# Routing of a graph layer: counts and ranks in three batches of tiles, products on two engines, another order of the last norms

### What is the reference?

```python
x = x + gnn(xn, ...) + mix(xn, ...)
h = layernorm(x)
logits = h @ gate_w + gate_b
top_probs, top_idx = top_k(softmax(logits), 2)
top_probs = top_probs / sum(top_probs)
dispatch = sum(one_hot(top_idx, 16) * top_probs[..., None])
hidden = silu(h @ w1[e]) * (h @ w2[e])          # for each expert e
x = x + sum_e (hidden @ w3[e]) * dispatch[:, e]
```

### What was edited?

Counts and ranks are made in three batches of tiles (0 to 5, 6 to 11, 12 to 24). The first two, with their `top2` and the low marks of tiles 0 to 5, stand inside the node update; the third stands behind it. The ranks come from matmuls that add a running count over tiles to a count within a tile, so that only the expert's offset is added once all counts are known. The low marks of all tiles are kept apart from the high marks, and those of tiles 6 to 11 are made after the last norms. Nine batches of three tiles replace the ten of five columns; the products with token numbers go to ScalarE, one instruction for each 80 columns. The norms have four buffers in place of two; the last batch of them has five tiles in place of seven, and their transposes use four banks. In the cut diff, long runs of removed lines (they are in the listing above) are left out.

```diff
-CH = 6
-CHUNKS = [(t, t + CH if t + 2 * CH <= NT else NT) for t in range(0, NT - CH, CH)]
+CHUNKS = ((0, 6), (6, 12), (12, 16), (16, 20), (20, NT))
 NB = -(-NT // 2)
-LAG = 8
-TC = 5
+XN2AT = {3: (0, 2), 4: (2, 4), 5: (4, 6), 6: (6, 8), 7: (8, 10), 8: (10, 12), 9: (12, 14), 10: (14, 18), 11: (18, 20)}
+RCUT = (0, 6, 12, NT)
+XN2B = 4
+TB = 3
+TAILB = (6, 7, 0, 1)
+RBANK = (2, 4, 4)
+TCUT = tuple(range(0, NT, TB)) + (NT,)
+NTC = len(TCUT) - 1
+ACUT = (0, 6, 12, 15, 18, 21, NT)
...
-        tok = sb("tok", [P, 2, NT])
+        tok = sb("tok", [P, NT, 2])
...
-        xt2 = [oflat[i][:, 0:D].rearrange("p (c q) -> p c q", c=DC) for i in range(2)]
+        xt2 = [oflat[i % 2][:, i // 2 * D:(i // 2 + 1) * D].rearrange("p (c q) -> p c q", c=DC) for i in range(4)]
...
-            def weigh(c, j, p):
+            def weigh(c):
+                a, b = TCUT[c], TCUT[c + 1]
                 pool.wait_ge(s_eq, c + 1)
...
+                if c == 0:
+                    pool.wait_ge(s_wts, 1)
+                if c >= 3:
+                    pool.wait_ge(s_tab, c - 2)
+                n = 2 * (b - a)
+                pool.tensor_tensor(tB[c % 3][:, 0:n, NS:2 * NS], tE[c % 2][:, 0:n, :],
+                                   wts[:, a:b, :].rearrange("p t k -> p (t k)").unsqueeze(2)
+                                   .to_broadcast([P, n, NS]), ALU.mult).then_inc(s_hotw, 1)
+            for c in range(NTC):
+                weigh(c)
...
+            for i in range(4):
+                copy_xt2(NT - 5 + i, i, TAILB[i])
+            copy_lg(NT - 5, TAILB[0])
+            copy_lg(NT - 4, TAILB[1])
+            copy_xt2(NT - 1, 0, TAILB[0])
+            copy_lg(NT - 3, TAILB[2])
+            copy_lg(NT - 2, TAILB[3])
+            copy_lg(NT - 1, TAILB[0])
             act.wait_ge(s_dif, 1)
             act.activation(exw[:, :], exw[:, :], ACT.Exp).then_inc(s_ex, 1)
+            for c in range(NTC):
+                act.wait_ge(s_eq, c + 1)
+                if c >= 3:
+                    act.wait_ge(s_tab, c - 2)
+                for i in range(2 * (TCUT[c + 1] - TCUT[c])):
+                    last = act.activation(tB[c % 3][:, i, 0:NS], tE[c % 2][:, i, :], ACT.Copy,
+                                          scale=tok[:, TCUT[c] + i // 2, i % 2:i % 2 + 1])
+                last.then_inc(s_hot, 1)
...
+                if b == NT:
+                    link(dve.tensor_scalar(ohk[:, NT - 1, :, :], ohk[:, NT - 1, :, :], valid[:, 0:1], None, ALU.mult))
+            def count(r):
+                a, b = RCUT[r], RCUT[r + 1]
+                link(dve.tensor_tensor(me[r][:, :, 1:].rearrange("p e t -> p t e"), ohk[:, a:b, 0, :], ohk[:, a:b, 1, :],
+                                       ALU.add))
+                if r == 0:
+                    link(dve.memset(me[r][:, :, 0], 0.0))
+                else:
+                    link(dve.tensor_copy(me[r][:, :, 0], cu[r - 1][:, :, RCUT[r] - RCUT[r - 1]]))
+                flat = lambda ap: ap.rearrange("p a b -> p (a b)")
+                link(dve.tensor_tensor_scan(flat(cu[r]), flat(mask[r // 2]), flat(me[r]), 0.0, ALU.mult, ALU.add))
+                dve.sem_inc(s_m12, 1)
+            def ranks(r):
+                a, b = RCUT[r], RCUT[r + 1]
+                n = b - a
+                of = ps[:, RBANK[r], D:D + NX * n].rearrange("p (e t) -> p t e", e=NX)
+                link(dve.tensor_tensor(t_b[:, a:b, :, :], ohk[:, a:b, :, :],
+                                       of.unsqueeze(2).to_broadcast([P, n, 2, NX]), ALU.mult))
+                link(dve.tensor_reduce(hsel[:, a:b, :], t_b[:, a:b, :, :], X, ALU.add))
+                dve.sem_inc(s_rk, 1)
+                link(dve.tensor_copy(rank[:, a:b, :], hsel[:, a:b, :]))
+                link(dve.tensor_scalar(slo[:, a:b, :], rank[:, a:b, :], P - 1, None, ALU.bitwise_and))
+                link(dve.tensor_scalar(shi[:, a:b, :], rank[:, a:b, :], 7, None, ALU.arith_shift_right))
+            def low_marks(c):
+                a, b = ACUT[c], ACUT[c + 1]
+                shape = [P, b - a, P]
+                for k in range(2):
+                    last = dve.tensor_tensor(tA[k][:, a:b, :], iota[:, 0:P].unsqueeze(1).to_broadcast(shape),
+                                             slo[:, a:b, k].unsqueeze(2).to_broadcast(shape), ALU.is_equal)
+                last.then_inc(s_lo, 1)
+            dve.tensor_scalar(upto, before[:, :], -1.0, None, ALU.add)
+            for m in mask:
+                link(dve.memset(m, 1.0))
+                link(dve.memset(m[:, :, 0], 0.0))
+            for v in range(NB):
+                n = min(2, NT - 2 * v)
+                x1(v, v % 2, n)
+                for t in range(*XN2AT.get(v, (0, 0))):
+                    xn2(t)
+                if v == 8:
+                    ranks(0)
+                if v == 11:
+                    ranks(1)
+                dve.wait_ge(s_x1, v + 3)
+                for k in range(n):
+                    last = stats(2 * v + k)
                 link(last)
-                for t in range(t0, end):
-                    last = moments(t)
-                link(last)
-                layer_stats(t0, end - t0)
+                for t0, end in CHUNKS:
+                    if (end - 1) // 2 == v:
+                        for t in range(t0, end):
+                            last = moments(t)
+                        link(last)
+                        layer_stats(t0, end - t0)
+                if v == 7:
+                    top2(0, 6)
+                    count(0)
+                if v == 9:
+                    low_marks(0)
+                if v == 10:
+                    top2(6, 12)
+                    count(1)
...
             for t in range(*CHUNKS[-1]):
-                xn2(t, t // 2, t % 2)
-            link(dve.memset(onerow, 1.0))
-            top2(CHUNKS[-2][0], NT)
-
+                xn2(t)
+            low_marks(1)
+            top2(12, 20)
+            top2(20, NT)
+            count(2)
             link(dve.tensor_tensor(exw[:, :], top[:, 1, :], top[:, 0, :], ALU.subtract))
             dve.sem_inc(s_dif, 1)
...
+            dve.wait_ge(s_cnt, 1)
+            link(dve.tensor_scalar(c_i[:, :], ps[:, RBANK[2], D + 13 * NX:D + 14 * NX], float(SB - 1), None, ALU.add))
+            link(dve.tensor_scalar(c_i[:, :], c_i[:, :], SB.bit_length() - 1, None, ALU.arith_shift_right))
+            link(dve.tensor_copy(c_e, c_i[:, :]))
+            link(dve.tensor_tensor_scan(cend, ones[:, 0:NX], c_e, 0.0, ALU.mult, ALU.add))
+            ranks(2)
+            link(dve.tensor_tensor(off, cend, c_e, ALU.subtract))
+            each = lambda ap: ap.rearrange("p t k e -> p (t k) e")
+            link(dve.tensor_tensor(each(t_b), each(ohk), off.unsqueeze(1).to_broadcast([P, 2 * NT, NX]), ALU.mult))
+            link(dve.tensor_reduce(hsel, t_b, X, ALU.add))
+            link(dve.scalar_tensor_tensor(hif, hsel, float(SB // P), shi, ALU.mult, ALU.add))
+            def high_marks(c):
+                if c >= 2:
+                    dve.wait_ge(s_hot, c - 1)
+                    dve.wait_ge(s_hotw, c - 1)
+                a, b = TCUT[c], TCUT[c + 1]
+                shape = [P, 2 * (b - a), NS]
+                dve.tensor_tensor(tE[c % 2][:, 0:2 * (b - a), :], iota[:, 0:NS].unsqueeze(1).to_broadcast(shape),
+                                  hif[:, a:b, :].rearrange("p t k -> p (t k)").unsqueeze(2).to_broadcast(shape),
+                                  ALU.is_equal).then_inc(s_eq, 1)
+            high_marks(0)
             dve.wait_ge(s_ex, 1)
             link(dve.tensor_scalar(v_a[:, 0:NT], exw[:, :], 1.0, None, ALU.add))
...
+            link(dve.reciprocal(wts[:, :, 0], v_a[:, 0:NT]))
+            link(dve.tensor_tensor(wts[:, :, 1], wts[:, :, 0], exw[:, :], ALU.mult))
+            link(dve.tensor_scalar(wts[:, NT - 1, :], wts[:, NT - 1, :], valid[:, 0:1], None, ALU.mult))
+            dve.sem_inc(s_wts, 1)
+            high_marks(1)
...
+            for c in range(2, NTC):
+                if 2 <= c - 1 < len(ACUT) - 1:
+                    low_marks(c - 1)
+                high_marks(c)
...
+            dve.wait_ge(s_tab, NTC)
             held, row = tf
-            link(dve.tensor_copy(wslot[:, :], ps[:, 2, NS:2 * NS]))
             link(dve.tensor_scalar(held, ps[:, 2, 0:NS], 1.0, None, ALU.is_ge))
             link(dve.tensor_tensor(row, ps[:, 2, 0:NS], held, ALU.subtract))
             link(dve.tensor_copy(tab[:, :], row))
+            dve.sem_inc(s_tabi, 1)
+            link(dve.tensor_copy(wslot[:, :], ps[:, 2, NS:2 * NS]))
+            dve.sem_inc(s_tabi, 1)
             link(dve.tensor_tensor(row, row, spare[:, :], ALU.subtract))
             link(dve.tensor_tensor(row, row, held, ALU.mult))
             link(dve.tensor_tensor(dest[:, :], row, spare[:, :], ALU.add))
...
+                if v == 10:
+                    pe.wait_ge(s_rk, 1)
...
+            def count(r):
+                n = RCUT[r + 1] - RCUT[r]
+                pe.wait_ge(s_m12, r + 1)
```

(184 more changed lines are left out.)

99 lines of the change are left out of this document (18 added, 81 removed).

### What does the profiler show before the change?

The page is one execution under the profiler, slowest core; times in us unless marked ns, Lnnn a source line. Parts: engine busy times, 40 slices in busy tenths (PEclk is TensorE's granted clock), DMA queues, the critical chain, the costliest instruction groups (busy, mean ns, idle before and its releaser), DMA issues.

```text
span 1152.9 us, 23532 instructions
## 1 busy us (share of the span) xinstructions
PE 1047.0 (91%) x7924; PEld 987.5 (86%) x7924; DVE 883.9 (77%) x1291; ACT 664.8 (58%) x1010; POOL 785.7 (68%) x781
## 2 busy tenths in 40 slices
PE   4895999999999999999999969983499999999992
PEld 2464899999999999999999969972499999999992
DVE  7765898899888888888898825858667777777760
ACT  2442666666666666666666534430067677677661
POOL 5877777777777777777777856401456777777752
PEclk9997999999999999999999989975899999999996
DMA  7211444444444444444454301222268988888854
GB/s 241 75 46 32 133 138 143 147 141 143 138 142 143 145 143 142 139 142 140 145 145 141 100 2 55 94 90 75 70 188 230 238 232 228 221 239 234 229 128 129
DMA packets 115672, 165.14 MB, mean 143 GB/s; under 512 B 15377, under 2 KB 88134, under 8 KB 115526
## 3 DMA queue, kind: packets, MB, share of 16 engines
q1 hardware_dynamic: 83926, 95.11, 25.6%
q0 software_dynamic: 31104, 68.19, 23.9%
q10 hardware_dynamic: 560, 0.79, 0.2%
HBM read 145.55 MB, written 21.68 MB: 145 GB/s over the span
## 4 chain that ended last, share of the span: by engine, by line
PE 85%; DVE 4%; POOL 4%; issue 3%; SPq 1%; DMA 1%; ACT 0%; DVEq 0%; POOLq 0%; PEld 0%; ACTq 0%; PEldq 0%
PE ps L1407 24%; PE ps L1575 16%; PE ps L1418 15%; PE ps L1587 8%; PE ps L1397 8%; PE ps L1462 3%; PE ps L1339 2%; PE ps L1479 2%; PE ps L1470 2%; PE ps L1562 1%; PE ps L1493 1%; PE ps L1348 1%; PE ps L1332 1%; PE ps L1349 1%; DVE xnT L1258 1%
## 5 line engine op out<-in xcount | busy, mean ns | idle before, releaser
L1407 PE MATMUL ps<-fr 128*128 128x256 f32 x2352 | 305.3, 286 | 0.0
L1407 PEld LDWEIGHTS ps<-fr 128*128 128x128 f32 x2352 | 288.0, 191 | 0.3
L585 POOL DMA_INDIRECT big<-xn_rows,srcs x200 | 220.7, 1104 | 60.8 <-issue 60.8
L585 POOL DMA_INDIRECT hgx<-xn_rows,srcs x192 | 210.8, 1098 | 58.5 <-issue 58.5
L730 ACT ACTIVATE h1f<-ps,b 128x512 f32<-128x512 f32 x196 | 124.0, 684 | 167.7 <-PE ps L1397 167.3
L1418 PEld LDWEIGHTS ps<-oh,big 128*128 128x128 f32 x1568 | 189.8, 192 | 11.3 <-DVE big L1092 3.1
L1575 PE MATMUL ps<-fr 128*128 128x256 f32 x1536 | 192.3, 285 | 2.7 <-issue 2.7
L1575 PEld LDWEIGHTS ps<-fr 128*128 128x128 f32 x1536 | 188.8, 194 | 3.3 <-issue 3.3
L1418 PE MATMUL ps<-oh,big 128*128 128x96 f32 x1568 | 188.4, 273 | 3.0 <-DVE big L1101 3.0
L1074 DVE TENSOR_TENSOR fr<-h1f,fr 128x1024 fp32r<-128x1024 f32 x98 | 120.1, 1225 | 51.7 <-ACT fr L733 51.5
L1277 DVE TENSOR_TENSOR fr<-big,fr 128x1024 fp32r<-128x1024 f32 x96 | 117.4, 1223 | 30.3 <-ACT fr L838 30.0
(11 more groups left out here) (191 smaller groups left out, 1386.6 us busy)
## 6 DMA issues: line engine op xcount, KB each, us to landing
big<-in_w SPq DMA_DIRECT2D x128, 256.0 KB, 4.1
rbf<-in_rbf SPq DMA_DIRECT2D x98, 256.0 KB, 2.9
big<-in_w SPq DMA_DIRECT2D x32, 512.0 KB, 3.9
xn_rows<-xn SPq DMA_DIRECT2D x38, 128.0 KB, 1.7
big<-xn_rows,srcs POOLq DMA_INDIRECT x200, 3.2
out<-out_rows SPq DMA_DIRECT2D x1, 3125.0 KB, 11.8
hgx<-xn_rows,srcs POOLq DMA_INDIRECT x192, 3.1
out_rows<-x_nodes SPq DMA_DIRECT2D x3, 768.0 KB, 3.7
```

The lines of the kernel that those rows point to most:

```text
L585: pool.indirect_dma_start(hg[i % HB][:, s, :], None, xn_d[:, :], bass.IndirectOffsetOnAxis(srcs[:, col:col + 1], 0))\
L1407: last = mm(ps[:, 2 + 4 * p + s // 2, (s % 2) * D:(s % 2 + 1) * D], h1s[p][a][:, c, s * P:(s + 1) * P], W2s[b][:, c, :], start=c == 0 and ...
```

### What were the times without the change?

| what | value |
|---|---|
| median of 3 runs | 1156.8 us (1155.61 to 1158.43) |
| the profiled execution's own time | 1154.72 us |
| its span | 1152.9 us |
| PE, DVE, ACT, POOL busy | 91%, 77%, 58%, 68% |
| last node update ends, TensorE | 761.8 us |
| statistics of the last seven tiles end, VectorE | 765.8 us |
| first operation of the last `top2` | 777.39 us |
| first gather of expert rows issued by GpSimd | 828.05 us |
| first expert matmul | 835.28 us |

### What was expected?

VectorE's chain between the last node update and the first expert block was taken to set the end. Gains of 4, 7, 10 and 1 us, 22 less 3 of costs, gave 19 us: 1137 us, range 1131 to 1145.

### Faster or slower?

The edit hardly moved the run time (-0.26%).

| what | before | after |
|---|---|---|
| median of 20 runs | 1157.78 us (1154.62 to 1160.23) | 1154.99 us (1150.25 to 1157.04) |
| ratio after to before, 95% interval | | 0.9974 (0.9963 to 0.9984) |
| profiled execution, own time and span | 1154.72, 1152.9 us | 1150.25, 1148.5 us |
| first matmul of the node update | 675.37 us | 673.90 us |
| addition to `x` of pair 7, VectorE | 731.75 us | 730.76 us |

The kernel is 0.26% faster, 2.8 us by the medians, where 20 us were forecast. The stretch from the last addition to the first expert matmul (the "tail") went from 73.4 to 55.3 us, 18.1 less. The stretch between the additions of pairs 7 and 12 went from 30.1 to 44.15 us, 14.1 more.

A forecast was written before the change was run, and what follows sets the result against it.

The forecast's parts named there:

- VectorE has idle time in the node update: Node update: VectorE's new work there should mostly hide in its idle time; no cost was put on it.
- TensorE's own new work: Node update: two counts and two more transposed tiles on TensorE would cost about 2 us.
- The way to the other side that was named: Node update and batches: VectorE's additions held up, 13 us of stalls, batches still 2.4 us, slots gaining 7; 1160 us; slower 0.03.
- Norms and last top-two: After the node update: five tiles with four banks bring the last top-two's end to 778 us, 4 us less.
- Table given to GpSimd earlier: Routing behind the batches: the table goes to GpSimd ahead of four other operations, 1 us less.
- ScalarE's casts of weights: Routing: the casts now come behind ScalarE's products, perhaps a microsecond more.
- Slots: Between last top-two and batches: fewer columns in the last count, no scan, offset added once; 9 us for 16, 7 less.
- Batches of marks: Routing behind the slots: nine batches at 1.6 to 1.9 us with the start make 16 us, 10 less.

### Why was the prediction wrong?

**The main cause.** The change took 18.1 us out of the time from the last addition to `x` in the node update to the first expert matmul, and gave 14.1 us back in the node update itself, because VectorE had no room for the new work in the pairs where it was put. With the counts, ranks and low marks of the first two batches put behind the last norms, and the two top-twos left where they were, the part of the node update from pair 7's addition to pair 12's took 32.6 us in place of 44.15. It had taken 30.1 us before the change.

**The step that failed.** The prediction said that VectorE has idle time in the node update, so that its new work there should mostly hide. It put that work at nothing, gave no row for the idle time and no sum by pairs, and allowed 2 us in all for the node update, for TensorE's own new work. In the pairs in question VectorE had been busy for 23.6 of 30.1 us; 9.4 us of work came on top of 6.5 us of idle time. And the work came in a burst: 13.3 us of it in pair 7, whose matmuls take 7.1 us. TensorE waited 6.5 us for the first count and 2.1 us for the second; in all it was idle for 8.5 us where it had been idle for 0.2. The count matmuls took 2.2 us, so TensorE's own new work was sized rightly. The other matmuls took 3.6 us more, at a granted clock of 0.50 for 4.8 us behind the first wait and of 0.66 over the last 7 us. These sum to 14.1 us.

**What the cost is not.** It is not the counts' waits alone. With the first count one pair later, TensorE waited 4.5 us for the addition of pair 8 instead, and the part from pair 7 to pair 12 shrank by 2.5 us only. Putting the first top-two ahead of the layer statistics cut it by 4.2 us. With both counts later and the first top-two and the low marks moved to other pairs, it came to 37.05 us, and the kernel to 1148.8 us. So order and burst were worth up to 7 us; a little of that is 1.4 us of rank work that this kernel does behind the last norms. In it, too, TensorE waited 2.2 us for a count, 24 matmuls behind it took 1.5 us more than in the pairs ahead, and the last addition came 3.0 us late behind VectorE's other work. Whether a finer spread would hide the work is open. Some 4 us of the 13.3 us burst are operations that took longer while GpSimd was at work; no run took that part away.

**The way to the other side that was named** had this mechanism: VectorE's additions held up, TensorE waiting and losing clock. Its 13 us were near the measured 14.1, but it was held for unlikely; a sum by pairs would have shown it. From the 1156.8 us that the kernel before took on record, its two terms, 13 us more and 7 us less, give 1162.8 us and not the 1160 that it states. It also had a batch stay at 2.4 us, by the hand-over between engines; a batch did take 2.3 us, but because of GpSimd's products, as shown below. The time did not pass the kernel before, because the norms with the last top-two gained 4.9 us and the batches 5.2 us, which that sum leaves out.

**Norms and last top-two**: forecast 4 us less, measured 4.9. **Table given to GpSimd earlier**: forecast 1 us, measured 1.1. No run took these apart. **ScalarE's casts of weights** were to cost a microsecond; from the first gather to the first expert matmul it took 0.3 us more.

**Slots**: forecast 7 us less, measured 7.2, and that is partly luck. The work that makes the table of block experts took 2.5 us there before and now stands behind the second high marks, which the forecast did not reckon with; without that move the slots would have gained some 4.7 us.

**Batches of marks**: forecast 10 us less at 1.6 to 1.9 us a batch, measured 5.2 us less at 2.3 us. ScalarE's six products took 1.62 us against a forecast of 1.5, and GpSimd's 1.24 us against 1.5. The size missed was VectorE's: its low marks took 1.81 us a batch beside GpSimd's product. With that product cut to one element behind the third batch they took 1.01 us, a batch 1.51 us and all batches together 19.15 us in place of 21.25. So GpSimd's part of the miss is at least 2.1 us. The table of block experts, which now stands between the second and the third batch, is 3.0 us more by the trace; no run moved it back.

The Trainium skill states in "SBUF — State Buffer", section "SBUF: two separate sides", that VectorE and GpSimd share a port pair as an exclusive lock, which a VectorE operation with two SBUF inputs needs while GpSimd reads SBUF. The trace agrees: in the batches the marks with two such inputs were lengthened, as were steps of the layer statistics in pair 7, while `tensor_reduce` in the top-two stayed at 0.25 us.

### What carries over to other kernels?

Before work is moved under another engine's loop, add up the receiving engine's work for each step of that loop, not for the span: it hides only while each step's sum stays below the step, and while all steps' sum stays below the stretch. Taking away the wait that the profile names is no proof of its cost; with the first count one pair later, 4.5 of 6.5 us came back as another wait on the same queue. A wait can also cost behind its end, at the lower clock, so that a burst of 13 us in a step of 7 us costs more than the difference. And a forecast for a stage that comes true should still be checked for work that left the stage for the next one.

### What did the runs show of the hardware?

- Tiny VectorE operations can cost as much as large ones when GpSimd is at work: in pair 7 a step on 128x4 elements took 1.15 and 1.24 us (0.16 us alone) while GpSimd ran subtractions of 1.3 us one after the other, and each of the two ended as the subtraction beside it ended. In pair 7 such operations made some 4 us of the 13.3 (an estimate, from the same operations without GpSimd).

```profile
736.02 1.32 POOL L508 TENSOR_TENSOR fr<-h1f,fr 128x512 fp32r<-128x512 f32 x1 [3.06 <-ACT fr L798]
736.21 1.15 DVE L937 SCALAR_TENSOR_TENSOR v_b<-v_a,v_c 128x4 f32<-128x4 f32 x1
737.35 1.27 POOL L508 TENSOR_TENSOR fr<-xnT,fr 128x512 fp32r<-128x512 f32 x1
737.40 1.24 DVE L938 SCALAR_TENSOR_TENSOR rstd<-v_b,rstd 128x4 f32<-128x4 f32 x1
```

- A wait of TensorE of 2.1 us, in the changed kernel at the second count, was followed by matmuls at the slower level: the transposes of two tiles took 1.01 us against 0.44 us. In the kernel with the first two batches behind the norms TensorE waited 2.5 us for one addition, and the granted clock of that stretch still read 1.00.
- The stage ahead of the node update, the same code in all kernels, ended anywhere from 673.9 to 680.4 us. That is more than the whole effect measured, so single spans say little here; stretches between two events of one trace say more.
